# Scan: the order of the DMA issues, of GpSimd's dt*x, and of ScalarE's copy of y

### What is the reference?

```python
def step(h, inp):
    dt_t, B_t, C_t, x_t = inp
    h = h * jnp.exp(dt_t[..., None] * A[None]) + (dt_t * x_t)[..., None] * B_t[:, :, None, :]
    return (h, jnp.einsum('bkcn,bkn->bkc', h, C_t))
_, ys = lax.scan(step, h0, (dt_l, Bs_l, Cs_l, xs_l))
```

### Which lines change?

SyncE's queue issues `store_rows` and four loads of dx earlier, and `load_b(s + 1, 0)` ahead of `load_dt(6 * s + 6)`. GpSimd makes dt*x of the next step in p = 6 and 7 in place of 7 and 8, in p = 6 ahead of its product with B. ScalarE copies y in r = 2 in place of r = 1, and in r = 2 copies dx ahead of the decay.

```diff
--- before.py
+++ after.py
@@ -509,19 +509,19 @@
                 for s in range(NSTEP):
                     load_c(s, 1)
                     load_dx(6 * s + 5)
+                    store_rows(s + 1)
+                    load_dx(6 * s + 3)
                     load_dt(6 * s + 4)
-                    load_dx(6 * s + 3)
-                    store_rows(s + 1)
+                    load_dx(6 * s + 4)
                     load_dt(6 * s + 5)
-                    load_dx(6 * s + 4)
+                    load_b(s + 1, 0)
                     load_dt(6 * s + 6)
-                    load_b(s + 1, 0)
                     load_dx(6 * s + 8)
+                    load_dx(6 * s + 6)
                     load_dt(6 * s + 7)
-                    load_dx(6 * s + 6)
+                    load_dx(6 * s + 7)
                     load_c(s + 1, 0)
                     load_dt(6 * s + 8)
-                    load_dx(6 * s + 7)
                     load_b(s + 1, 1)
                     load_dt(6 * s + 9)
 
@@ -682,10 +682,12 @@
                         copy_z(s + 2, 0)
                     if p == 6:
                         softplus(s + 1)
+                    if r == 2:
+                        copy_dx(P + 2)
                     decays(2 * P + 2)
-                    if r == 1 and P >= 6:
+                    if r == 2 and P >= 6:
                         store_y(P // 6 - 1)
-                    if r in (5, 2, 3, 4):
+                    if r in (5, 3, 4):
                         copy_dx(P + 2)
                     keep_last(P)
                     decays(2 * P + 3)
@@ -767,10 +769,10 @@
                     s, p, h, r = pair_of_step(P)
                     if P:
                         times_c(P - 1)
+                    if p in (6, 7) and s + 1 < NSTEP:
+                        times_x(s + 1, p - 6)
                     if r in (0, 5):
                         make_u(P + 3)
-                    if p in (7, 8) and s + 1 < NSTEP:
-                        times_x(s + 1, p - 7)
                 times_c(LAST - 1)
         for s in (*dt_loaded, *dx_loaded, *b_loaded, *c_loaded):
             nc.gpsimd.sem_clear(s)
```

### What did one profiled run look like?

How to read it: one execution, slowest core, us unless ns; L and a number is a source line. 1 busy time by engine, 2 the same in 40 slices (tenths; PEclk the granted TensorE clock), 3 DMA queues, 4 the chain that set the end, 5 groups by cost and what they waited for, 6 DMA issues and landing times. The chain is left out here.

```text
span 31701.6 us, 155505 instructions
## 1 busy us (share of the span) xinstructions
PE 21864.5 (69%) x40992; PEld 5726.7 (18%) x40992; DVE 22793.5 (72%) x11912; ACT 14161.4 (45%) x17217; POOL 20794.0 (66%) x5013
## 2 busy tenths in 40 slices
PE   7777477774777747777477774777747777477774
PEld 1121111211112111121111211112111121111211
DVE  7848678486784857848578485784867848678486
ACT  5535255352553525535255352553525535255352
POOL 6839378393783937839378393783937839378393
PEclk8878688786887868878688886887868878688786
DMA  4525345253452534525345253452534525345253
GB/s 112 121 49 130 74 113 120 51 129 75 112 119 51 130 76 110 119 51 129 76 111 119 53 130 75 110 118 52 128 75 112 120 50 130 76 111 119 51 128 75
DMA packets 1063979, 3083.26 MB, mean 97 GB/s; under 512 B 326904, under 2 KB 345496, under 8 KB 1053872
## 3 DMA queue, kind: packets, MB, share of 16 engines
q1 hardware_dynamic: 1063088, 3073.31, 43.1%
HBM read 1280.32 MB, written 165.22 MB: 46 GB/s over the span
## 5 line engine op out<-in xcount | busy, mean ns | idle before, releaser
L723 DVE TENSOR_TENSOR_SCAN arena<-ps,arena 128x1024 f32<-128x1024 f32 x6144 | 13947.2, 2318 | 973.6 <-ACT ps L651 973.5
L760 POOL TENSOR_TENSOR arena<-arena 128x2048 f32<-128x2048 f32 x3072 | 13855.3, 4526 | 1042.1 <-ACT arena L660 1030.3
L565 PE MATMUL ps<-arena,scan_consts 128*32 128x512 f32 x24576 | 12001.3, 659 | 3337.5 <-POOL arena L760 3334.9
L651 ACT ACTIVATE ps<-arena 128x1024 f32<-128x1024 f32 x6144 | 6813.5, 1110 | 6779.5 <-DVE arena L723 6774.4
L706 DVE TENSOR_TENSOR arena<-ps,arena 128x2048 f32<-128x2048 f32 x2048 | 4692.6, 2291 | 1944.1 <-ACT ps L636 1939.6
L565 PEld LDWEIGHTS ps<-arena,scan_consts 128*32 128x32 f32 x24576 | 2648.5, 120 | 13000.2 <-issue 8091.1
L752 POOL TENSOR_TENSOR arena<-arena 128x2048 f32<-128x2048 f32 x1024 | 4636.1, 4527 | 315.8 <-DMA arena<-arena 254.1
L549 PE MATMUL ps<-xs,arena 96*128 96x512 f32 (+1 forms) x4096 | 2975.8, 880 | 899.0 <-DVE arena L706 866.7
L740 POOL TENSOR_TENSOR arena<-arena,xs 96x1024 f32<-96x1024 f32 x512 | 1339.0, 2616 | 2088.8 <-ACT arena L621 2088.8
L636 ACT ACTIVATE ps<-arena 128x1024 f32<-128x1024 f32 x2048 | 2075.8, 1014 | 1153.3 <-DMA arena<-arena 1152.7
L1027 POOL TENSOR_TENSOR arena<-arena 96x1024 f32<-96x1024 f32 x192 | 445.9, 2341 | 3089.5 <-DVE arena L1118 3089.5
(11 more groups left out here) (116 smaller groups left out, 12601.4 us busy)
## 6 DMA issues: line engine op xcount, KB each, us to landing
arena<-arena SPq DMA_DIRECT2D x3072, 512.0 KB, 7.4
arena<-rows_scratch SPq DMA_DIRECT2D x2048, 512.0 KB, 7.3
rows_scratch<-arena SPq DMA_DIRECT2D x256, 128.0 KB, 8.0
gate_scratch<-arena SPq DMA_DIRECT2D x64, 384.0 KB, 3.4
arena<-gate_scratch SPq DMA_DIRECT2D x64, 384.0 KB, 5.7
xs<-x_in SPq DMA_DIRECT2D x8, 3072.0 KB, 24.1
out<-arena SPq DMA_DIRECT2D x64, 384.0 KB, 3.0
fold_scratch<-arena SPq DMA_DIRECT2D x8, 2916.0 KB, 16.6
```

Of the source, the lines that this page charges most:

```text
L565: mm = pe.matmul(ps[32 * q:32 * q + 32, YBANK + half, :], state_sum, ring[:, P % RING, u, half * T:(half + 1) * T], start=False, stop=r == ...
L651: act.activation(decay_bank(U), dt_rep[:, dt_slot[g], :], ACT.Exp, scale=neg_a[:, col:col + 1])\
L723: v.tensor_tensor_scan(state, flip(decay_bank(U), k), state, 0.0 if first else carry[:, p, u:u + 1], ALU.mult, ALU.add).then_inc(S.h_made, 1)
L760: pool.tensor_tensor(ring[:, P % RING], ring[:, P % RING], c_rep[:, 2 * n:2 * n + 2, :], ALU.mult)\
```

### How fast was the old version?

| | before |
|---|---|
| median of three runs | 31683.03 us (31682.96 to 31694.49) |
| the profiled execution's own time | 31703.38 us |
| its span | 31701.6 us |
| VectorE busy | 22793.5 us (72%) |
| GpSimd busy | 20794.0 us (66%) |
| TensorE busy, matmul | 21864.5 us (69%) |
| ScalarE busy | 14161.4 us (45%) |
| mean granted TensorE clock | 0.811 |

### What was predicted before the run?

VectorE running dry, then GpSimd's own work, was taken to bound the scan, capping the gain near 1042 us at 30641 us. Winning 3.4 of 4.1 us a step, 256 x 3.4 = 870 us, gave 30820 us, range 30620 to 31220.

### Faster or slower?

New time over old: 0.9658, so faster.

| | before | after |
|---|---|---|
| median, two rounds of runs | 31688.76 us (31682.96 to 31696.14) | 30604.61 us (30601.18 to 30609.90) |
| ratio to before | 1 | 0.9658, 95% interval 0.9646 to 0.9669 |
| profiled execution's span | 31701.6 us | 30601.5 us |
| VectorE busy | 22793.5 us (72%) | 22758.1 us (74%) |
| GpSimd busy | 20794.0 us (66%) | 20768.1 us (68%) |

The kernel is 1084 us faster.

The account below looks back on a forecast made before the run.

Parts of the forecast that it names:

- main cause: In the scan, VectorE running dry in three places sets the stage, with GpSimd's own work behind it; a step takes about 81.3 us.
- The limit: In the scan, GpSimd's own work is some 77.2 us a step; its 4.1 us of idle caps the gain near 1042 us.
- The step that failed: In the scan, 3.4 of GpSimd's 4.1 us of idle a step are won, 870 us, as the copy of y may wait again.
- the cap itself: GpSimd's idle before its products with C caps the gain near 1042 us, at 30641 us.
- VectorE's waits for dx: VectorE's multiply waits 3.49 and 5.06 us in two steps for the copy of dx; these go, about 4 us a step.
- how far dt*x moves: On GpSimd, the first dt*x comes one product of 4.5 us earlier, the second 7 us.
- The copy of y: It waits 4.11 us for TensorE, holding a scan back 3.73 us in one step of two; a slot later sums should be there.
- way to a slower kernel: Late copy of y holds back TensorE's next half; the scan's stall grows some 1.5 us a step, about 32070 us; slower: 0.08.
- a third place: The 0.78 us wait before VectorE's multiply goes, since its copy is now ahead of the decay.

### Why was the prediction right in its main cause and wrong in its size?

**The main cause.** Two lists that are worked through in order made VectorE run dry, SyncE's list of loads and ScalarE's list of copies. With both mended, GpSimd, which multiplies what VectorE has scanned, no longer idles inside the scan: its idle before the products with C fell from 1042.1 us to 0.0, and that is 1042.1 of the 1084 us won. With the order of SyncE's list put back alone the kernel took 31077.09 us (ratio 0.9787 to before, where the whole change has 0.9658), and with the copy of y put back alone 31057.68 us (0.9786). Each is thus worth about 1.3%, and the copy of dx ahead of the decay 0.28% more (0.9686 with it put back). In each of these runs the idle that came back before the products with C is close to the time that came back: 428.8, 420.8 and 86.8 us of idle for 409, 406 and 89 us.

**The limit.** The prediction said that GpSimd's own work, some 77.2 us a step, caps the gain near 1042 us. That GpSimd is the limit held. With one of GpSimd's twelve products with C halved in each step, the ratio fell from 0.9658 to 0.9480, some 564 us, for 545 us less busy time; with four of VectorE's 24 scans halved, 1014 us of VectorE's busy time went and the kernel stayed at 30602.95 us (0.9655). The Trainium skill, page "GPSIMD Engine Reference", section "3.1 Elementwise — side-by-side cycle accounting", has 4497 ns on GpSimd and 2293 ns on VectorE for a float32 tensor_tensor add of 2048 elements. The trace agrees, with 4529 ns for GpSimd's product with C and 2285 ns for VectorE's product with B, multiplies of the same size.

**The step that failed.** GpSimd idled 4.1 us a step before its products with C (1042.1 us over 256 steps). The prediction took only 3.4 of these 4.1 us as won, 870 us in all, since the moved copy of y might wait again when GpSimd lags. All of it was won. The copy did wait again (1079.9 us over the kernel, 1311.6 before), and the waits of VectorE did not vanish either: 572.3 us before scans and 1249.0 us before products are left. None of it shows before GpSimd's products with C, whose idle is 0.0. The prediction charged a wait on the engine that works ahead against the one that sets the pace, though VectorE had slack: its scans and products make 72.7 us a step, GpSimd's work 77.3 us. The term should have been all of the 4.1 us: 31683 - 1042 = 30641 us, which the range held.

The second miss is the cap itself, which the prediction took as nearly a floor: the measured 30604.61 us lies 36 us under it, and the range's low end lay only 21 us under it. The busy time of the products with C fell by 31 us (13855.3 to 13824.2) at the same length of one (4526 and 4529 ns): back to back, their recorded spans overlap by some 0.04 us (4.53 us long, starting 4.49 us apart), and a product next to idle time has no such overlap. Some 11 us of the 1084 us are then not assigned. The two profiled executions are 1100.1 us apart, which leaves 27 us; GpSimd's three largest changes of idle outside the scan, 16.2, 7.7 and 6.1 us less, are of that size, and no run takes them apart.

**The loads.** The prediction expected VectorE's waits for dx, 3.49 and 5.06 us in two steps, to go, by two means: dt*x made earlier, and loads issued sooner. Over the kernel, without the sixteen starts of a scan, VectorE's waits for the copy of dx fell from 1362 us to 659 us, so half of them stayed. In the time only the second means counts. With dt*x put back alone the kernel took 30636.98 us (0.9652, the same as the whole change), though the copy of dx then waited 1278.5 us for transfers in place of 393.8 us. With dt*x early and SyncE's list in its old order it took 31077.09 us (0.9787), the same ratio as with ScalarE's order changed alone. The prediction also misread how far dt*x moves: it has the first one product of 4.5 us earlier and the second 7 us, but by the order of GpSimd's list the first passes two products, 9.0 us, and the second one, 4.5 us. In the kernel before, the load of dx stood behind the load of C, which waited for a product of GpSimd to end at 1108.3 us; it went at 1110.55 us. The whole list was put back at once, so that this one load is the cause is read from these rows and not shown by a run of its own. The Trainium skill, page "DMA: Bandwidth & Descriptors", section "Anatomy of one DMA — SWDGE (gpsimd) path", says that DMA engines do not wait on semaphores and that any such wait is on the issuing sequencer. It says so of DMAs issued by GpSimd; here SyncE issues them, and the rows agree: the load of C was issued at 1108.31 us, as that product ended.

**The copy of y.** The prediction saw it hold a scan back by 3.73 us in one step of two. That understated it once the loads are mended: with the order of the loads and dt*x changed and ScalarE as before (31233.03 us, 0.9839) the copy waits 4.00 and 5.02 us in the two steps read, and VectorE's waits for decays rise from 974 to 1509 us. Part of what the loads give is given back there. The prediction's way to a slower kernel, in which the later copy of y holds back TensorE and the stall of the scan grows, did not come about: TensorE's waits for that copy rose only from 786.5 to 851.3 us, and VectorE's waits for decays fell from 973.5 to 233.9 us.

**The copy of dx.** The prediction called the 0.78 us before VectorE's multiply a third place. It is small by itself, but with y copied a slot later and this copy left behind it, VectorE's multiply waits 1.74 to 4.41 us, as the copy of dx then stands behind a copy that may wait for TensorE. The order within the slot is part of the move. Something else now stands ahead of it in some slots: ScalarE's waits for TensorE before its copy of z grew from 208.8 to 711.6 us.

### What carries over to other kernels?

Work out each engine's own work inside the stage, and its idle there: an engine at 66% of the span can be at 95% of a stage, and its idle is then what a change of order can win. Count a wait only if it reaches that engine; here, with dt*x put back, VectorE waited 518 us longer for the copy of dx, and the time stayed the same within noise, as GpSimd was full. Where an engine or a queue works through a fixed list, look at what the item ahead waits for, and put an item that may wait (for a result of the slowest engine, say) behind those that another engine needs next.

### What did the runs show that was not expected?

The new order of the loads with the earlier dt*x was worth 1.61% alone, ScalarE's new order 2.13% alone, and both together 3.42%: nearly a sum, although each made the waits that it left alone grow (VectorE's waits for decays from 974 to 1509 us in the first, for the copy of dx from 1940 to 2281 us in the second). With both, GpSimd has no idle left before its products with C, so the sum of 3.74% was out of reach.

The mean granted TensorE clock did not go with the time: 0.828 in the run with the queue and dt*x changed, at 31233.03 us, and 0.789 in the run with ScalarE's order changed, at 31060.25 us. The time of this kernel followed GpSimd's idle before its products with C, 575.5 and 417.3 us in these two: against the whole change they are 574 and 409 us slower by their ratios.

GpSimd's dt*x takes two durations in one shape, 96x1024: 2.89 us in steps that read x by columns and 2.35 us in those that read it by rows. These are both in GpSimd's timeline of after, a step apart. They start 77.43 us apart, and the next step's follows 76.37 us later; the prediction's sum of GpSimd's work in a step was 77.2 us.

```profile
1034.51 2.89 POOL L742 TENSOR_TENSOR arena<-arena,xs 96x1024 f32<-96x1024 f32 x1
...
1111.94 2.34 POOL L742 TENSOR_TENSOR arena<-arena,xs 96x1024 f32<-96x1024 f32 x1
```

That the order of reading is the cause is inferred from which steps show it; no run took it apart.
